# Layer 0: sample 0's output chain moved from the transposes' PSUM banks to the scores' banks, spread over the heads

**Trace summary.** How to read it: one execution, slowest core, us unless ns; L and a number is a source line. 1 busy time by engine, 2 the same in 40 slices (tenths; PEclk the granted TensorE clock), 3 DMA queues, 4 the chain that set the end, 5 groups by cost and what they waited for, 6 DMA issues and landing times.

```text
span 1297.2 us, 22848 instructions
## 1 busy us (share of the span) xinstructions
PE 1187.7 (92%) x8404; PEld 988.4 (76%) x8404; DVE 830.5 (64%) x2630; ACT 648.9 (50%) x1363; POOL 153.4 (12%) x184
## 2 busy tenths in 40 slices
PE   3899899889889989979999988989999999999996
PEld 3767788766788877769876778877778787788875
DVE  5725437873646874645776445778778677788563
ACT  2236533235634224744233643438666776968663
POOL 4899302200000000000000000000000000000000
PEclk9999979999979999998999987989998899999898
DMA  8200000100000010000010200120000010000000
GB/s 313 85 17 1 1 1 1 49 17 1 2 1 1 1 53 14 2 1 1 1 34 17 68 1 1 41 82 25 1 1 25 1 33 25 1 18 26 26 17 17
DMA packets 21388, 33.27 MB, mean 26 GB/s; under 512 B 11424, under 2 KB 12192, under 8 KB 20128
## 3 DMA queue, kind: packets, MB, share of 16 engines
q1 hardware_dynamic: 21280, 31.82, 7.3%
HBM read 27.62 MB, written 4.19 MB: 25 GB/s over the span
## 4 chain that ended last, share of the span: by engine, by line
PE 74%; DVE 13%; ACT 8%; issue 3%; POOL 1%; DVEq 0%; ACTq 0%; POOLq 0%
PE ps L504 41%; PE ps L747 6%; PE ps L645 4%; PE ps L663 2%; PE ps L662 2%; DVE z L1589 2%; DVE arena L1779 2%; PE ps L661 2%; DVE arena L1406 2%; PE ps L637 1%; PE ps L635 1%; PE ps L608 1%; ACT L1263 1%; PE ps L621 1%; PE ps L886 1%
## 5 line engine op out<-in xcount | busy, mean ns | idle before, releaser
L504 PE MATMUL ps<-arena,wts 128*128 128x256 f16 (+1 forms) x1344 | 189.2, 295 | 20.6 <-ACTq L477 20.6
L504 PE MATMUL ps<-wts,arena 128*128 128x256 f32 (+2 forms) x1008 | 201.0, 357 | 3.8 <-ACT arena L1347 3.2
L504 PEld LDWEIGHTS ps<-arena,wts 128*128 128x128 f16 (+1 forms) x1344 | 153.2, 115 | 49.1 <-issue 20.5
L504 PEld LDWEIGHTS ps<-wts,arena 128*128 128x128 f32 (+1 forms) x1008 | 154.6, 155 | 41.3 <-ACT arena L1347 4.0
L1589 DVE SCALAR_TENSOR_TENSOR z<-ps,small,z 128x256 f32<-128x256 f32 x256 | 123.9, 484 | 41.3 <-PE ps L747 26.8
L1197 ACT ACTIVATE pq<-ps 128x512 f32<-128x512 f32 x72 | 43.0, 598 | 169.1 <-PE ps L504 169.0
L747 PE MATMUL ps<-wts,pq 128*128 128x256 f32 x512 | 120.8, 380 | 6.2 <-DVE z L1589 6.2
L747 PEld LDWEIGHTS ps<-wts,pq 128*128 128x128 f32 x512 | 92.6, 190 | 18.7 <-DVE z L1589 4.9
L645 PE MATMUL ps<-ident,pq 128*128 128x128 f32 x384 | 73.9, 306 | 33.1 <-DVE arena L1506 12.3
L1106 ACT ACTIVATE pq<-pq,nms 128x128 f32<-128x128 f32 x128 | 50.9, 398 | 92.1 <-DVE nms L1479 92.1
L1477 DVE CUSTOM_DVE_ANT_0 pq<-ps,mb 128x128 f32<-128x128 f32 x128 | 36.6, 286 | 86.0 <-PE ps L637 85.7
(11 more groups left out here) (286 smaller groups left out, 2402.3 us busy)
## 6 DMA issues: line engine op xcount, KB each, us to landing
cT<-in_cT SPq DMA_DIRECT2D x16, 256.0 KB, 2.7
wts<-in_up SPq DMA_DIRECT2D x1, 2304.0 KB, 15.5
wts<-in_down SPq DMA_DIRECT2D x1, 2304.0 KB, 20.5
xT<-in_xT SPq DMA_DIRECT2D x8, 256.0 KB, 4.0
xin<-in_x SPq DMA_DIRECT2D x8, 256.0 KB, 2.9
xmid<-xin SPq DMA_DIRECT2D x8, 256.0 KB, 2.0
wts<-in_w SPq DMA_DIRECT2D x2, 1024.0 KB, 5.0
wts<-in_c SPq DMA_DIRECT2D x16, 128.0 KB, 3.2
```

Of the source, the lines that this page charges most:

```text
L504: ins = mm(out_, l, r, start=(n == 0), stop=(n == len(pairs) - 1))
```

**Starting point.**

| what | number |
|---|---|
| median of 3 runs | 1303.24 us |
| profiled execution | 1298.92 us, span 1297.2 us |
| PE (TensorE matmul) busy | 1187.7 us, 92% |
| DVE (VectorE) busy | 830.5 us, 64% |
| ACT (ScalarE) busy | 648.9 us, 50% |
| PE's share of the chain that ended last | 74% |
| mean granted TensorE clock | 0.944 |

**Task.**

```python
# cross attention, layer 0 (inner = 16 heads x 64)
weights = einsum('bqhd,bkhd->bhqk', q, k) * scale + masks
weights = softmax(weights, axis=-1)
out = einsum('bhqk,bkhd->bqhd', weights, v).reshape(batch, seq, -1)
x = layernorm(x + out @ Wo.T + bo)
# feed forward, layer 0: 2 shared and 16 routed experts, the best 4 by
probs = softmax(x @ router_w.T)
x = layernorm(x + shared(x) + sum of gate_e * expert_e(x))
```

**Modification.** Sample 0's chain begins at step 10 in place of 22: its four `turn_out` lie at steps 10, 14, 18 and 22, the projection at 24, the transposes at 30, the router at 32. Its tiles take the bank `free`, the first of the two scores' banks that the pair of heads of this even step does not take, and each is put ahead of the step's heads on TensorE. Three of sample 1's four `turn_out` go into the loop too (steps 26, 34 and 36); the fourth stays behind the first expert. On VectorE the residual is split from the statistics of the norm, and the two lie in different steps.

```diff
@@ -56,7 +56,9 @@
 FAR = 3e38
 MID = P // 2
 UNITS = [(s, h) for s in range(NS) for h in range(AH)]
-OUT0 = AH + 6
+TURN0 = {4 * i + 10: 2 * i for i in range(AM // 2)}
+PROJ0, BACK0, ROUTE0 = AH + 8, AH + 14, AH + 16
+TURN1 = {AH + 10: 0, AH + 18: 2, AH + 20: 4}
 UPS = 16.0
 SBLK = 3 * P
 
@@ -789,6 +791,17 @@
                     else:
                         colproj3(s, "Q", wqh, z1h[s], [("zT1", s, "out"), ("halfq",)], AM)
                 for n in range(len(UNITS) + 5):
+                    free = (n + 2 - n % 2) % 4
+                    if n in TURN0:
+                        turn_out(0, TURN0[n], free)
+                    if n in TURN1:
+                        turn_out(1, TURN1[n], free)
+                    if n == PROJ0:
+                        out_proj(0, free)
+                    if n == BACK0:
+                        transposes(0, "zT2", z2[0], ("z2", 0), free)
+                    if n == ROUTE0:
+                        router(0, free)
                     if n < len(UNITS) and n % 2 == 0:
                         attn_scores(n, UNITS[n][0], UNITS[n][1] // 2)
                     if 0 <= n - 3 < len(UNITS):
@@ -796,14 +809,6 @@
                     if 0 <= n - 5 < len(UNITS):
                         attn_values(n - 5, *UNITS[n - 5])
 
-                    if OUT0 <= n < OUT0 + AM // 2:
-                        turn_out(0, 2 * (n - OUT0), 4 + n % 2)
-                    if n == OUT0 + AM // 2:
-                        out_proj(0, 4 + n % 2)
-                    if n == OUT0 + 7:
-                        transposes(0, "zT2", z2[0], ("z2", 0), 4 + n % 2)
-                    if n == OUT0 + 9:
-                        router(0, 4 + n % 2)
                 eng.wait_ge(*pe.at("halves"))
                 pe.stage("moe")
                 for s in range(NS):
@@ -815,7 +820,7 @@
 
                         if s == 0:
                             if e == 0:
-                                for m in range(0, AM, 2):
+                                for m in range(6, AM, 2):
                                     turn_out(1, m)
                             if e == 2:
                                 out_proj(1)
@@ -1174,19 +1179,20 @@
                     QT = carve_a(s)[0][0]
                     for m in range(0, AM, 2):
                         evict(("Q", s, m), flat(QT[:, m:m + 2, :]), scale=AD ** -0.5 / ups)
-                for n in range(len(UNITS) + 4):
+                for n in range(len(UNITS) + 5):
+                    if n in TURN0:
+                        turned(0, TURN0[n])
+                    if n in TURN1:
+                        turned(1, TURN1[n])
+                    if n == PROJ0 + 2:
+                        ln_rstd(0, "ln_2", TT)
+                    if n == BACK0:
+                        moe_in(0)
                     if n < len(UNITS):
                         attn_exp(n, *UNITS[n])
                     if 0 <= n - 3 < len(UNITS):
                         attn_pt(n - 3, *UNITS[n - 3])
-                    if OUT0 <= n < OUT0 + AM // 2:
-                        m = 2 * (n - OUT0)
-                        turned(0, m)
-                    if n == OUT0 + 5:
-                        ln_rstd(0, "ln_2", TT)
-                    if n == OUT0 + 7:
-                        moe_in(0)
-                    if n == OUT0 + 10:
+                    if n == ROUTE0 + 1:
                         gates(0)
                 act.stage("moe")
                 for s in range(NS):
@@ -1510,12 +1516,15 @@
                 if v.turn:
                     lower(("OT", s, m), ("OTh", s, m), oth(s, m), ("OT", s, m, "out"))
 
-            def residual(s, key, base, dst, lnkey):
+            def added(s, key, base, dst):
                 eng.wait_ge(*v.at("zb", s))
                 eng.wait_ge(*v.at(key, s))
                 V_.scalar_tensor_tensor(dst[:, :, :], psv((key, s)).rearrange("p (t c) -> p t c", t=TT),
                                         1.0 / UPS if v.turn else 1.0, base, ALU.mult, ALU.add).then_inc(
                     *v.up((key, s, "out")))
+
+            def residual(s, key, base, dst, lnkey):
+                added(s, key, base, dst)
                 eng.wait_ge(*v.own())
                 ln_stats(s, lnkey, dst)
 
@@ -1647,29 +1656,33 @@
                     eng.wait_ge(*v.at("zT1", s))
                     V_.tensor_tensor(z[s][:, :, :], z[s][:, :, :], rowb(bo_, C), ALU.add).then_inc(*v.up(("zb", s)))
                 for n in range(len(UNITS) + 6):
+                    if n == PROJ0:
+                        added(0, "xo", z[0][:, :, :], z2[0])
                     if n < len(UNITS):
                         attn_max(n, *UNITS[n])
+                    if n in TURN0:
+                        turned_low(0, TURN0[n])
+                    if n in TURN1:
+                        turned_low(1, TURN1[n])
+                    if n == BACK0:
+                        moe_low(0)
                     if 0 <= n - 3 < len(UNITS):
                         attn_pt(n - 3, *UNITS[n - 3])
                     if 0 <= n - 6 < len(UNITS):
                         attn_norm(n - 6, *UNITS[n - 6])
-                    if OUT0 <= n < OUT0 + AM // 2:
-                        turned_low(0, 2 * (n - OUT0))
-                    if n == OUT0 + 4:
-                        residual(0, "xo", z[0][:, :, :], z2[0], "ln_2")
-                    if n == OUT0 + 6:
+                    if n == PROJ0 + 1:
+                        ln_stats(0, "ln_2", z2[0])
+                    if n == PROJ0 + 2:
                         ln_apply(0, "ln_2", z2[0], z2[0], ("z2", 0))
-                    if n == OUT0 + 7:
-                        moe_low(0)
-                    if n == OUT0 + 9:
+                    if n == ROUTE0:
                         route(0)
-                    if n == OUT0 + 11:
+                    if n == ROUTE0 + 2:
                         route2(0)
                 v.stage("moe")
                 for s in range(NS):
                     for e in range(0, NE, 2):
                         if e == 0 and s == 0:
-                            for m in range(0, AM, 2):
+                            for m in range(6, AM, 2):
                                 turned_low(1, m)
                         if e == 0:
                             eng.wait_ge(*v.at("shared", s))
```

**Predicted.** The prediction took TensorE to set the pace in layer 0's head loop; 1303.2 - 25.5 (bank waits) + 6 (new waits) - 18 (clock) = 1266 us, range 1244 to 1292 us.

**Effect.** Change in run time: -3.5%.

| | before | after |
|---|---|---|
| median of 4 runs | 1304.43 us | 1257.55 us (1247.31 to 1261.29) |
| profiled span | 1297.2 us | 1255.9 us |
| mean granted clock | 0.944 | 0.960 |
| PE busy | 1187.7 us | 1166.3 us |
| end of layer 0 (start of its last expert matmul) | 865.0 us | 814.6 us |

The ratio is 0.9646, with a 95% interval of 0.96 to 0.9692: faster by 46.9 us. Ratios and their intervals leave out runs that took over 1.5% longer than the fastest of the same kernel; the medians are of all runs. Instructions are as many as before (8404 matmuls); TensorE is busy for 21.4 us less, since fewer of them ran at the low clock.

What follows compares the result with a forecast made beforehand.

Steps and rivals of the forecast that it cites:

- the heads' transposes wait for the chain's tiles in their two banks: Layer 0's head loop: transposes wait until VectorE empties sample 0's output tiles, 25.5 us over four turns; most should go.
- the clock falls because of the gaps: Behind each output chain in layer 0: the granted clock drops after the stretch with gaps, about 29 us over four turns.
- the clock's term: Ends of layer 0's four turns: 7.35 us lost in one window, about 29 us together, about 60% back, 18 us.
- The thin last steps: Last steps of the head loop: they still leave gaps, so only about 60% of the clock loss comes back.
- Three of sample 1's turns come out of the expert stage into the loop, which costs TensorE nothing net: Sample 1's output tiles, moved from expert stage to head loop: the work is the same, no net TensorE cost.
- New waits: Layer 0's four turns: added waits estimated at 1.5 us a turn, 6 us in all.
- the two reasons given: For the 6 us of added waits: the 48-matmul projection keeps VectorE from new scores; routing sits in the loop's last steps.
- The way to the other side: Five chain steps a turn, 4 us gaps each on VectorE: 80 us against 25.5 removed, near 1358 us; slower: chance 0.05.

**Why the prediction was right, and where it missed.**

The prediction was 1266 us, 1244 to 1292 us; the time is 1257.55 us. The main cause of the 46.9 us is that TensorE no longer pauses for the output chain's tiles, and it paid twice: 25.5 us of waits are gone, and the granted clock no longer falls behind them. What the low clock cost at the ends of the four turns is estimated, from length and clock of the windows, at 37.2 us before and 3.3 us after; by TensorE's busy time in layer 0, 713.7 us before and 683.3 after, the clock gave 30.4 us. Against this stand 7.9 us of new waits at the first experts.

- That the heads' transposes wait for the chain's tiles in their two banks, and that this goes when the bank is asked for two steps later, was right. The chain at its new steps but in a bank of the transposes gave 1310.73 us (38.4 us of waits), the chain in the scores' banks but at its old steps 1320.5 us (the scores wait up to 3.3 us), both together 1257.55 us. Neither half gains by itself.
- That the clock falls because of the gaps was right, and is shown: with the gaps of the old schedule filled by extra matmuls, and every wait kept, the clock stayed at 0.98 to 1.00 at the ends of the turns, where it had been 0.85 to 0.88, and the kernel took 1282.25 us against 1305.75 us. That is half of the gain from the clock alone. The Trainium skill, in the page "TensorE: Matmul & The Clock Gate", section "Part 1: The HAM clock gate", says that the slow clock is the default and activity releases it; the run agrees, as with more matmuls the clock held.
- But not every gap does it. With the chain at its new steps and in a bank of the transposes TensorE waited 38.4 us, more than before, and the clock at the ends of the turns was 0.95 to 1.00; its matmuls took 18.7 us less than before. So the new steps brought back more than half of the clock without removing the gaps, and the prediction's link from gaps to clock holds for those of the old steps, which were up to 1.75 us long and close together. With the new steps they were about 1 us and lay apart; which of the two counts these runs don't show.
- The size of the clock's term was off. The prediction took 7.35 us a turn, 29 us in all, from one window and gave 60% back, 18 us; by the same way of counting the loss was 37.2 us, since the low clock reached beyond that window (8.4 us in each of three turns) and cost 12 us in the last turn, and 33.9 us came back (30.4 by busy time). The thin last steps, which were to keep part of the loss, did not lower the clock in two of the four turns (1.00) and hardly in the others (0.98).
- "Three of sample 1's turns come out of the expert stage into the loop, which costs TensorE nothing net" was wrong. With them back behind the first expert the kernel took 1239.23 us, ratio 0.9521 in place of 0.9646, and layer 0 ended 14.5 us earlier: they cost 14.5 to 16 us. TensorE's work is the same, but by the trace VectorE's split of these tiles lands around the routing's chain, and the experts wait for what comes behind it.
- New waits were put at 6 us and measured 7.9 us, so the size was near; but the place was not. Of the two reasons given, the projection brought none: TensorE goes from the projection (336.08 to 341.41 us in turn 1) through the heads without a wait until 349.7 us. The routing in the last steps brought them only together with sample 1's turns: with these back behind the first expert, and the routing where it was, there was no wait at the passage.
- The way to the other side, waits on VectorE at every chain step, did not come with the change: the scores' banks are drained in time with four steps between the tiles, and with two steps as well (1250.34 us).

The sum gave 37.5 us: 19.5 of waits and 18 of clock. Layer 0 gained 50.4 us: 20.0 of idle time and 30.4 of matmuls at a higher clock. The whole run gained less than layer 0 in the profiled executions (41.3 us), as layer 1 took 430.0 us in the one and 439.1 us in the other. That the forecast came within 9 us of the time is so in part luck: the clock's term was 12 us or more too small, and the slower layer 1, which was no term of the sum, took 9 us of that back.

**What to carry to other kernels.**

Where a side chain shares a bank with a pipelined loop, what counts is how many steps lie between its tile and the next use of the bank, and that the tile stands ahead of the work that feeds the other engines; a new bank at the old place can be worse than the old one. Price a pause of TensorE at its own length and look behind it: here the clock behind the pauses cost more (30.4 us came back by busy time) than the pauses (25.5 us), and extra matmuls in the gaps won 23.5 us with no wait removed. Work of the same engine that is only moved is not free if another engine's half of it lands ahead of something that a later stage waits for.

**What was not expected of the hardware.**

- How long the low clock lasts differs much. Before, in turn 1, it came right behind a pause of 1.75 us and covered the window from 370 to 385 us (0.51) although TensorE was busy for 14.06 us of the 15. After the change a pause of 2.93 us in the same turn was followed by some 3 us of it only (0.89 in the 15 us around it; at half clock 15 x 0.11 / 0.5 = 3.3 us, an estimate).
- Shorter pauses that lie apart hardly lowered it: with the new steps in the old banks TensorE worked 12.25 us of 15 from 340 to 355 us and 12.50 us from 370 to 385 us, and the clock stayed at 1.00. Before, it worked 10.81 and 12.11 us of 15 in the two windows ahead of the fall, with single pauses up to 1.75 us where they were about 1 us here.
- Layer 1, the same in all these kernels, takes either 430 us at a clock of 0.93 (before; new steps in the old banks) or 437 to 440 us at 0.91 (the others). One profiled execution of each kernel can't tell whether the schedule of layer 0 has a part in it. The times of one kernel fall into such groups too: with sample 0's turns two steps apart, four runs took 1249.31 to 1251.3 us at a mean clock of 0.965 to 0.969, and two 1259.81 and 1261.05 us at 0.957 to 0.959. So one schedule reaches both; that the difference lies in layer 1 there is not shown.
